# Writing out the hardware loops of four engines in a fused language-model layer

### Which function is being tuned?

```python
h = gelu(layernorm(feats(x) @ w1 + b1) * gamma + beta) @ w2 + b2      # encoder; feats: 32 DFT bins of the signal
def fast_rnn(x):                                                     # on layernorm(h); 8 heads of 32; the scans run
    q, k, v, rk, rv, beta, rbeta = split(layer_norm(x) @ slow_W.T)    # over the 8 sequences, the 2048 tokens are batch
    # q, k: elu + 1, normalised; rk: softmax; beta, rbeta: sigmoid
    def ff_step(W, (q, k, v, b)):
        W = W + (b * (v - W @ k))[:, None] * k[None, :]
        return W, W @ q                                              # z
    def rec_step((R, h), (z, k, v, b)):
        qr = softmax(h)
        R = R + (b * (v - R @ k))[:, None] * k[None, :]
        h = z + R @ qr
        return (R, h), h
    return x + hs @ out_W.T
def moe(x):                                                          # on layernorm(h)
    w = softmax(top2(x @ gate_w + gate_b))                            # 2 of 16 experts
    y = x + sum(w * (relu(x @ w1[e] + b1[e]) @ w2[e] + b2[e]))
    return layernorm(y) * gamma + beta
h = h + fast_rnn(layernorm(h)); h = h + moe(layernorm(h))
```

### What was edited?

Seven `Fori` loops become Python `for` loops, so that the program holds each iteration as instructions of its own, with constants for the counts of waits and for the addresses. Nothing else differs.

```diff
-            with pool.Fori(1, NT - 2) as t:
+            for t in range(1, NT - 2):
                 gate_inputs(t)
...
             encode(0)
-            with dve.Fori(1, PAIRS) as s:
+            for s in range(1, PAIRS):
                 encode(s)
                 store_tokens(s - 1)
...
-            with dve.Fori(2, NT - 2) as t:
+            for t in range(2, NT - 2):
                 iteration(t)
...
-            with pe.Fori(1, PAIRS - 1) as s:
+            for s in range(1, PAIRS - 1):
                 encode(s)
...
-            with pe.Fori(2, NT - 1) as t:
+            for t in range(2, NT - 1):
                 iteration(t)
...
-            with act.Fori(1, PAIRS - 1) as s:
+            for s in range(1, PAIRS - 1):
                 encode(s)
...
-            with act.Fori(2, NT - 1) as t:
+            for t in range(2, NT - 1):
                 iteration(t)
```

### What does the profiler show before the change?

One profiled execution on the slowest core, in us unless ns is written; L12 is line 12 of the kernel. 1 busy time (PEld: TensorE's weight loads), 2 busy tenths in 40 slices (PEclk: granted clock), 3 DMA queues, 4 the chain that ended last, 5 costly groups with the idle time before them and its releaser, 6 DMA issues. The chain is left out here.

```text
span 2688.0 us, 41824 instructions
## 1 busy us (share of the span) xinstructions
PE 1859.4 (69%) x13746; PEld 1128.0 (42%) x13746; DVE 2280.1 (85%) x4671; ACT 899.9 (33%) x1920; POOL 388.5 (14%) x261
## 2 busy tenths in 40 slices
PE   1783376868677685858585877868685868677665
PEld 1461163444435261625344352626253443536251
DVE  0478697999899999989898989999998989999981
ACT  0342222424233333333343433333333423343212
POOL 0000001203030302021120303020211203030303
PEclk9895586979889797979798997979797979989887
DMA  3000001112020202011110202020211111020202
GB/s 77 0 0 5 12 17 33 40 26 54 16 66 20 64 22 64 21 44 36 31 46 22 61 18 65 21 64 22 54 31 33 40 30 53 17 66 19 68 1 72
DMA packets 101055, 97.26 MB, mean 36 GB/s; under 512 B 38878, under 2 KB 67839, under 8 KB 100609
## 3 DMA queue, kind: packets, MB, share of 16 engines
q1 hardware_dynamic: 100834, 94.33, 13.4%
HBM read 80.64 MB, written 13.63 MB: 35 GB/s over the span
## 5 line engine op out<-in xcount | busy, mean ns | idle before, releaser
L499 POOL TENSOR_TENSOR gx<-xT,gb 128x512 f32<-128x512 f32 x256 | 387.8, 1517 | 2280.2 <-DMA gb<-g_rows 1705.1
L1274 PE MATMUL h_ps<-prod,ident 128*128 128x128 f32 x2304 | 304.0, 289 | 165.0 <-DVE prod L906 164.0
L1319 PE MATMUL l_pair<-gx,w 64*128 64x512 f32 x1024 | 320.5, 701 | 111.2 <-POOL gx L499 59.6
L1530 ACT ACTIVATE hT<-l_pair 128x1024 f32<-128x1024 f32 x256 | 263.9, 1031 | 292.7 <-PE l_pair L1319 292.5
L1274 PEld LDWEIGHTS h_ps<-prod,ident 128*128 128x128 f32 x2304 | 279.6, 199 | 191.8 <-DVE prod L906 189.2
L1274 PE MATMUL h_ps<-zprod,ident 128*128 128x128 f32 x2304 | 292.2, 281 | 27.4 <-DVE zprod L867 26.4
L1274 PEld LDWEIGHTS h_ps<-zprod,ident 128*128 128x128 f32 x2304 | 268.1, 192 | 78.4 <-issue 42.2
L1333 PE MATMUL y_ps<-hT,w 128*64 128x512 f32 x1024 | 295.9, 658 | 0.1
L887 DVE TENSOR_TENSOR prod<-rk,eh 128x384 f32<-128x384 f32 (+6 forms) x224 | 253.7, 1174 | 36.5 <-ACT eh L1574 36.5
L1147 PE MATMUL ring_ps<-slowT,oT 64*128 64x256 f32 (+1 forms) x768 | 188.3, 459 | 47.6 <-ACT v L1452 18.9
L867 DVE TENSOR_TENSOR zprod<-dots,u 128x128 f32<-128x128 f32 (+7 forms) x256 | 198.3, 816 | 6.5 <-PE h_ps L1274 3.5
(11 more groups left out here) (203 smaller groups left out, 2799.3 us busy)
## 6 DMA issues: line engine op xcount, KB each, us to landing
gb<-g_rows SPq DMA_DIRECT2D x256, 256.0 KB, 3.9
gram_rows<-exT SPq DMA_DIRECT2D x512, 16.0 KB, 1.8
raw<-gram_rows SPq DMA_DIRECT2D x128, 64.0 KB, 2.2
out_h<-h_all SPq DMA_DIRECT2D x16, 256.0 KB, 2.8
kqT<-in_dft SPq DMA_DIRECT2D x1, 1536.0 KB
w<-in_L_ffn_w SPq DMA_DIRECT2D x3, 512.0 KB
g_rows<-gT SPq DMA_DIRECT2D x16, 64.0 KB, 1.5
prod<-in_phase SPq DMA_DIRECT2D x1, 873.0 KB
```

The costliest lines, as they stand in the source:

```text
L499: pool.tensor_tensor(gx[e % 2][:], xT[:], gb[slot][:, e % CHUNK, :], ALU.mult).then_inc(gx_ready, 1)
L1274: mm = T_.matmul(h_ps[half][:, 0:HH * DH], ident[:], src[:, half * HH:(half + 1) * HH, j, :], start=(j == 0 and not last), stop=(j == m - ...
L1319: mm = T_.matmul(l1_ps[a], w1[rows, e, :], gx[e % 2][rows, :], start=True, stop=True)
L1530: S.activation(hT[e % 2][:], l1_pair[:], ACT.Relu).then_inc(hT_ready, 1)
```

### What were the times without the change?

| | before |
|---|---|
| median of 3 runs (lowest, highest) | 2690.21 us (2685.1, 2701.37) |
| profiled execution: its own time, its span | 2689.77 us, 2688.0 us |
| DVE busy | 2280.1 us, 85% |
| PE busy, weight loads | 1859.4 us, 69%; 1128.0 us, 42% |
| ACT busy | 899.9 us, 33% |
| POOL (GpSimd) busy | 388.5 us, 14% |
| executed instructions | 41,824 |
| instruction queues q8 and q14 | 2.24 MB and 0.69 MB in 221 packets |
| granted TensorE clock, mean | 0.851 |

### What was expected?

DVE was taken to bound the tile stage, busy 133.32 of 145 us. From 2690 us, 44 us for DVE's loop in 12 iterations and 7 us for the encoder came off: 2639, predicted as 2640 us, in 2622 to 2664.

### Faster or slower?

The kernel now needs 1.2% less time.

| | before | after |
|---|---|---|
| median, runs (lowest, highest) | 2687.65 us, 4 (2679.37, 2701.37) | 2656.6 us, 4 (2651.2, 2663.78) |
| ratio to before, 95% interval | | 0.9883 [0.9858, 0.9908] |
| profiled execution: its time, its span | 2689.77 us, 2688.0 us | 2657.42 us, 2655.6 us |
| executed instructions | 41,824 | 37,171 |
| instruction queues q8 and q14 | 2.93 MB | 2.39 MB |

The account below looks back on a forecast made before the run.

Parts of the forecast that it names:

- Main cause: Tile stage: DVE sets the pace, so removing its loop's turn gives (3.0 + 0.7) us in each of 12 iterations, 44 us.
- The 0.7 us of smaller pauses: Tile stage, L993 to L771: 20.43 us looped, 19.74 written out; 0.7 us an iteration goes, mostly pauses ahead of L561 and L927.
- The 3.0 us for the pause: Tile stage, before DVE's first instruction of an iteration: 35.5 us without releaser in 12 times; 3.0 us saved per iteration.
- The step that failed: Tile stage: PE, ACT and GpSimd have slack, so their loops' cost is not on the path; no gain counted for them.
- The way to a slower kernel: Straight code stalls on fetch: two more 3.1 us DVE pauses in each of 12 tiles, 2751 us; slower by over 1%: 0.03.
- The encoder's 7 us: Encoder: seven iterations lose a turn on DVE, six on PE and ACT; 1 us each, 7 us, estimated without a profile row.

Follow-up runs that it names:

- the second profile: The changed kernel, all loops written out, profiled again on another chip, where it took 2653.14 us, ratio 0.986 to the kernel before.

### Why was the prediction right, and where it missed?

The forecast was 2640 us, in 2622 to 2664, and the kernel took 2656.6 us (2653.1 on another chip). The direction and the main cause held; the gain was 31 and 40 us in the two comparisons, where 51 were forecast.

**Main cause, right.** The kernel became faster because DVE, the engine that sets the pace of the tile stage, no longer stops at the turn of its hardware loop. It had stood 35.5 us without a releaser ahead of the first instruction of an iteration; after the change it was 0.4 us. With the loops of the other engines alone written out, the pause stayed at 35.9 us and a middle tile took 146.73 us, against 146.78 before and 143.66 with all loops written out. With eight idle multiplications on DVE put where the pause had been, 5.9 us and so nearly twice as long, the gain was gone: 2699.77 us against 2653.14 without them and 2693.39 for the kernel before, on one chip.

**What the pause alone is worth is less than its length.** With four such multiplications, about as long as the pause, a middle tile took 144.97 us: 1.3 us more than without them (1.0 against the second profile of that kernel), and still 1.8 us less than before the change. So of some 3 us that the turn's pause takes, about 1 us a tile comes back when that much time is put in its place; the tile keeps the rest. Of the 1.8 us that it keeps, 0.64 lie between L993 and L771 (20.37 us to 19.73), where smaller pauses went with the loop. Another 0.7 us are DVE's waits for the exponentials of h (2.38 us a tile to 1.67). The other half microsecond is not assigned.

The Trainium skill, "Advanced Engine Details and Errata", section "Control Flow Timing", gives about 51 ns for an unconditional branch and 108 ns for a compare and branch. The pause here was 3.1 to 3.4 us, so the branch's own time is not what one pays at the turn of this loop. The same page of the Trainium skill, section "ISA Cache", gives an engine's instruction cache as 32 KB (128 KB on TensorE), in two lines of 256 instructions. Here the instruction queues moved 70 bytes for each executed instruction with the loops and 64 without, which agrees with bodies fetched again at every turn; that the pause is such a fetch was not isolated.

**The 0.7 us of smaller pauses, nearly right.** It was read as the difference between a looped and a written-out tile from L993 to L771; it came as 0.51 us. Of the pauses, 5.7 us ahead of L561 and 2.9 us ahead of L927 went, and in some tiles a short wait for PE came in their place.

**The 3.0 us for the pause, right in the sum.** The forecast took 12 pauses of 3.0 us. The trace has 11, of 3.1 to 3.4 us, for 12 iterations have 11 turns between them; at the loop's entry DVE stood 0.27 us:

```profile
556.86 0.69 DVE L993 TENSOR_TENSOR cen<-y_ps,xf 128x512 f32<-128x512 f32 x1 [0.27 <-issue]
```

The two come to the same 35.5 us. The stretch from L763 to L993, with the pause in it, became 3.61 us shorter a tile, and the pause is 2.9 of them. Inside the recurrence DVE's waits for the exponentials of h fell from 36.5 to 25.7 us in all, which the forecast did not have, and DVE's multiplications of L803 took 165.3 us against 159.8, which it did not have either.

**The step that failed: "PE, ACT and GpSimd have slack there, so what their loops cost is not on the path".** The other engines do have slack by busy time, but between two tiles a serial chain runs on PE and ACT beside DVE: last sums, copies of hs, its transposes, output matmuls, projections, transposes of xf, gate logits. Its head start was DVE's pause. Without it DVE reaches the copy of the logits (L939) first and waits there, 50.1 us in 15 times against 17.7 us in 5. From L771 to L763 a tile took 1.00 us longer on average, 12 us in all: 0.4 to 1.5 us in eleven tiles, near 5 us in one. With half of the output matmuls of this chain left out (and half of the heads missing from the result) and DVE's work the same, the stretch fell from 20.55 to 19.26 us. With 2.87 us of idle work on DVE ahead of the tile it fell to 19.47 us. Both show that the give-back is this chain's. The shares of busy time, 133 of 145 us for DVE and 107 for PE, could not tell this; the gap between the end of the logits and DVE's arrival at L939 could have. In the kernel before, with a pause of 3.1 us ahead of the tile, the logits of the tile whose L939 starts at 1169.58 us ended 1.2 us earlier:

```profile
1166.44 1.92 PE L1263 MATMUL vec_ps<-gate,xT 128*128 128x32 f32 x8 [0.47 <-ACT xT L1514]
```

The step failed in a second place, inside the recurrence: with the loops of PE, ACT and GpSimd alone written out, DVE's waits for ACT's exponentials fell from 36.5 to 27.1 us, so these loops did delay DVE there. In that kernel the stretch did not become shorter by it (106.77 us against 106.86).

**The way to a slower kernel did not appear.** Straight code was feared to stall DVE where the loop had not; L993 followed its predecessor within 0.1 us in each middle tile, and no wait without a releaser beyond 0.4 us in all is left on DVE.

**The chain also ran at a lower clock.** In the same 32 sums at the end of the recurrence, the windows of before and after read:

```profile
1286.70:1288.70 2.00, 1.96 (x17) 1.96 (x18) 1.12 (x1) 0.00 (x0) 0.00 (x0) 1.00 0.00 0
```

```profile
1277.60:1279.60 2.00, 1.96 (x9) 1.96 (x10) 1.91 (x4) 0.00 (x0) 0.00 (x0) 0.50 0.00 0
1279.60:1281.60 2.00, 2.00 (x16) 2.00 (x16) 1.97 (x5) 0.27 (x1) 0.00 (x0) 0.76 0.00 0
```

The granted clock is the third number from the end: 1.00 before (2.4 GHz) and 0.50 after (1.2 GHz), with 17 matmuls in 2 us against 9. The 32 sums took 3.84 us and then 5.22:

```profile
1286.74 3.84 PE L1274 MATMUL h_ps<-prod,ident 128*128 128x128 f32 x32 [2.64 <-DVE prod L906]
```

```profile
1277.64 5.22 PE L1274 MATMUL h_ps<-prod,ident 128*128 128x128 f32 x32 [2.64 <-DVE prod L906]
```

A short fall of the clock lay 71 to 67 us ahead of L993 in 8 of the 12 middle tiles of before. After the change it lies at L993, from 2 us ahead to 4 us behind, in all 12, and in 11 of 12 of the second profile, on the chain that now ends last. Those 1.4 us are half of this tile's wait of 2.62 us.

No run took the fall away alone, but one tile shows what it is worth. In the kernel with four idle multiplications the iteration behind the last padded one has neither pause nor pad, as after the change, and the fall did not come there. Its rows (window first: 1.00 is the granted clock):

```profile
2292.60:2298.60 6.00, 4.75 (x41) 4.54 (x42) 5.88 (x10) 1.30 (x4) 0.00 (x0) 1.00 0.00 0
```

```profile
2314.43 2.29 DVE L771 TENSOR_REDUCE rkm<-rk 128x64 f32<-128x2048 f32 x1
...
2320.27 0.29 DVE L939 COPY lg<-vec_ps 128x128 f32<-128x128 f32 x1 [1.23 <-PE vec_ps L1270]
2321.01 2.29 DVE L782 TENSOR_REDUCE rkm<-rk 128x64 f32<-128x2048 f32 x1 [0.46 <-ACT rk L1512]
```

and the same tile after the change, where the clock was 0.72:

```profile
2283.10:2289.10 6.00, 5.12 (x31) 5.12 (x32) 5.88 (x11) 0.27 (x1) 0.00 (x0) 0.72 0.00 0
```

```profile
2304.89 2.29 DVE L771 TENSOR_REDUCE rkm<-rk 128x64 f32<-128x2048 f32 x1
...
2312.36 0.29 DVE L939 COPY lg<-vec_ps 128x128 f32<-128x128 f32 x1 [2.86 <-PE vec_ps L1263]
2312.57 2.28 DVE L782 TENSOR_REDUCE rkm<-rk 128x64 f32<-128x2048 f32 x1
```

At full clock L771 to L782 took 6.58 us, as before the change, and nothing was given back; with the fall it took 7.68. In the padded tiles of the same kernel the fall came in 9 of 11 and cost nothing at this place in all but one, since there the chain had its head start. So in this tile it takes both, the missing head start and the fall. With half of the output matmuls left out the same shows in a weaker form: DVE waited at L939 for 0.04 us at most in the five middle tiles without the fall, and for up to 1.08 us in the seven with it. That the fall is needed for all of the 1.00 us rests on one tile and is likely, not shown.

**The encoder's 7 us, too much.** The forecast gave 1 us for each of seven iterations, without a row. At full clock an iteration takes 10.84 us written out and 10.99 us as a loop (starts of L633 at 136.86 and 147.85 us before, at 141.66 and 152.50 after): 0.15 us each, 1 us in all. So this term was about seven times too large. Against that, two executions of the same program with all loops written out reached the first L771 at 302.8 and at 294.4 us. The granted clock in the encoder made most of that difference; two windows of the first and one of the second, over the same iteration:

```profile
112.50:123.50 11.00, 8.81 (x32) 5.88 (x31) 4.81 (x16) 5.59 (x8) 0.00 (x0) 0.66 0.00 0
123.50:134.50 11.00, 11.00 (x34) 7.35 (x34) 5.52 (x9) 2.57 (x4) 0.00 (x0) 0.54 0.00 0
```

```profile
123.50:134.50 11.00, 9.35 (x56) 6.88 (x56) 8.78 (x23) 5.59 (x9) 0.00 (x0) 1.00 0.01 1
```

At a granted clock of 0.54 PE is busy all of the 11 us and finishes 34 matmuls; at 1.00 it finishes 56 in 9.35 us.

**The sum by what was measured.** 12 x (3.61 + 0.51 - 1.00) = 37 us in the middle tiles, where 44 were forecast, and about 1 us in the encoder, where 7 were. That is 38 us, between the timed 31 and 40; what separates these two was not taken apart, and the encoder's scatter above is of that size.

**What stays open.** With the loops of PE, ACT and GpSimd alone written out the kernel was timed at 0.9941 [0.9921, 0.996] of before, 16 us, and its trace shows almost none of them in the middle tiles. With DVE's loops alone it was 0.9895 [0.9851, 0.9938]. So DVE's loops carry most of the change, as far as these intervals tell, and the others perhaps some; how much of the chain's wait is PE's own turn could not be told.

### What carries over to other kernels?

A loop's turn is read in the trace as idle time with no releaser ahead of the first instruction of an iteration. Where the engine with that pause sets the pace, writing the loop out removes the pause, here 3.1 to 3.4 us in each tile of 147. Before counting all of it, look which other engine's chain ran during the pause. How long that chain ends before this engine needs it, here 1.2 us, says how much of the pause can go before a wait takes its place. Here 1.00 us of the 4.12 won in a tile was given back. Idle work of the pause's length, put back in its place, then measures what the pause alone was worth: here about 1 us a tile, while the rest of the gain stayed.

### What did the runs show of the hardware that was not expected?

- A loop's turn on DVE stopped it for 3.1 to 3.4 us, while the straight program of 37,171 instructions showed no such pause: L993 followed L906 within 0.1 us in each middle tile.
- Straight code moved fewer bytes in the instruction queues than loops, 2.39 against 2.93 MB.
- The place of a short fall of TensorE's clock moved with the change, from 71 to 67 us ahead of L993 to L993 itself, with the same matmuls in the same order. The same 32 took 3.84 us at a granted clock of 1.00 and 5.22 us where it was 0.50 to 0.76.
- Two executions of one program differed by 8.4 us at the end of its first stages, most of it through the clock in the encoder: a quarter of what the whole change brought.
